# Cross attention and a routed feed-forward layer: expert slots of 256 rows, first product formed turned

## The diff under test

A slot now has 256 rows, as two halves of 128 (`SUBS`), and the fixed count of slots is 39. The first product is formed turned: W1 chunks are the stationary operand, the turned input rows are streamed, 256 columns a matmul, and the result has the inner layer on the partitions, so the eight turnings of it are left out. The bias is added by ScalarE's Gelu, one instruction for each of eight chunks; after each pair of Gelus ScalarE makes the rounded half, and VectorE the rest of it. `b1` and `b2` of all experts stay in SBUF. The W1 halves are loaded once per slot (2 x 1 MB, two slots ahead, from ScalarE's queue); the W2 halves come per expert as before. The second product runs in the same step as the first, and each slot makes two indirect DMAs, one behind the other.

```diff
-REGION = B * P + P
+SUBS = 2
+TROWS = SUBS * P
+REGION = B * P + TROWS
 ROW = D + 2
 
 
 
-SLOTS = (2 * B * P + E * (P - 1) + E - 2) // P
+SLOTS = (2 * B * P + E * (TROWS - 1) + E - 2) // TROWS
...
-LOADED = 10 * 16
+LOADED = 4 * 16
...
+        self.w1_in = [whole.enter_context(nc.semaphore(f"w1_{j}_in")) for j in range(2)]
+        self.w_split = w_split
+
+    def load_first(self, eng, j, row):
+
+        for n, to in enumerate((self.w1_hi, self.w1_lo)):
+            at = slice(j * WIDE, j * WIDE + WIDE)
+            one = row + n if isinstance(row, int) else eng.snap(row + n)
+            eng.dma_start(to[:, at].bitcast(F32), self.w_split[bass.ds(one, 1), :, :].rearrange("a p n -> p (a n)")).then_inc(self.w1_in[j], 16)
 
     def load(self, eng, e):
 
         r = e % RING
         done = e * LOADED
-        eng.dma_start(self.b1[:, r * H:r * H + H], self.b1_src[e:e + 1, :].to_broadcast([P, H])).then_inc(self.came, 16)
-        eng.dma_start(self.b2[:, r * D:r * D + D], self.b2_src[e:e + 1, :].to_broadcast([P, D])).then_inc(self.came, 16)
-        done += 32
-        for n, to in enumerate((self.w1_hi, self.w1_lo, self.w2_hi, self.w2_lo)):
+        for n, to in ((2, self.w2_hi), (3, self.w2_lo)):
...
+                    weights.load_first(sp, 0, 0)
                     weights.load(sp, 0)
...
+            sp.dma_start(weights.b2[:, :].rearrange("p (e n) -> p e n", e=E), b2.rearrange("(a e) n -> a e n", a=1).to_broadcast([P, E, D])).then_inc(b2_in, 16)
...
+            nc.scalar.activation(weights.b1[:, :], b1_ps, ACT.Copy).then_inc(b1_ready, 1)
...
-        h_ps, ht_ps = psum("h_ps", [P, 2, 512]), psum("ht_ps", [P, 2, 4, P])
-        rt_ps, yo_ps = psum("rt_ps", [P, 4, P]), psum("yo_ps", [P, 512])
+        h_ps = psum("h_ps", [P, KH, TROWS])
+        rt_ps, yo_ps = psum("rt_ps", [P, KD, TROWS]), psum("yo_ps", [P, SUBS, 512])
...
+            weights.load_first(sp, 1, from_table(sp, tables.w1_row, 1, (E - 1) * 4))
...
+                for u in range(SUBS):
+                    if not (fixed and s < 1 and u < 1):
+                        pool.wait_ge(added, s * (16 * SUBS) + 16 * u)
+                    pool.wait_ge(y_ready, s * SUBS + u + 2)
+                    if not fixed:
+                        carry(pool, cells[:, 7 + u, :])
+                    pool.indirect_dma_start(
+                        out=sum_dram, out_offset=bass.IndirectOffsetOnAxis(ap=token[:, j, u:u + 1], axis=0),
+                        in_=y[:, j, u, :], in_offset=None, compute_op=ALU.add).then_inc(added, 16)
...
-            def high_hidden(s):
-                for a in range(2):
-                    act.wait_ge(ht_full, 2 * s + a + 1)
-                    nc.scalar.activation(hT_hi[:, 4 * a:4 * a + 4, :], ht_ps[:, a, :, :], ACT.Identity).then_inc(hT_hi_ready, 1)
...
             def gelu(s):
-                for a in range(2):
-                    act.wait_ge(h_biased, 2 * s + a + 1)
-                    nc.scalar.activation(hid[:, 512 * a:512 * a + 512], hid[:, 512 * a:512 * a + 512], ACT.Gelu).then_inc(h_ready, 1)
+                at = from_table(act, tables.b1_at, s, (E - 1) * KH)
+                for m in range(KH):
+                    if m % 2 == 0:
+                        act.wait_ge(h_full, s * (KH // 2) + m // 2 + 1)
+                    i = nc.scalar.activation(hT[:, m, :], h_ps[:, m, :], ACT.Gelu, bias=b1_all[:, bass.ds(at + m, 1)])
+                    if m % 2 == 1:
+                        i.then_inc(h_ready, 1)
+                        act.wait_ge(h_ready, s * (KH // 2) + m // 2 + 1)
+                        nc.scalar.activation(hT_hi[:, m - 1:m + 1, :], hT[:, m - 1:m + 1, :], ACT.Identity).then_inc(hT_hi_ready, 1)
...
+            def load_weights(s, j):
+
+                row = from_table(act, tables.w1_row, s + 2 if isinstance(s, int) else act.snap(s + 2), (E - 1) * 4)
+                weights.load_first(act, j, row)
...
-                high_hidden(s)
                 if more:
                     load(after, 1 - j)
+                if more or s == SLOTS - 3:
+                    load_weights(s, j)
...
-            def low_hidden(s):
-                for a in range(2):
-                    dve.wait_ge(hT_hi_ready, 2 * s + a + 1)
-                    nc.vector.tensor_tensor(hT_lo[:, 4 * a:4 * a + 4, :], ht_ps[:, a, :, :],
-                                            hT_hi[:, 4 * a:4 * a + 4, :].bitcast(F32), ALU.subtract).then_inc(hT_ready, 1)
...
+            def halves(s):
+                for q in range(KH // 2):
+                    part = slice(2 * q, 2 * q + 2)
+                    dve.wait_ge(hT_hi_ready, s * (KH // 2) + q + 1)
+                    nc.vector.tensor_tensor(hT_lo[:, part, :], hT[:, part, :], hT_hi[:, part, :].bitcast(F32), ALU.subtract).then_inc(hT_ready, 1)
+
+            def outputs(s, j, u):
                 if not (isinstance(s, int) and s < 2):
-                    dve.wait_ge(added, s * 16 - 16)
+                    dve.wait_ge(added, s * (16 * SUBS) - 16 * SUBS)
                 dve.wait_ge(b2w_ready, s + 1)
-                dve.wait_ge(yo_full, s + 1)
-                nc.vector.scalar_tensor_tensor(out=y[:, j, :], in0=yo_ps[:, 0:D], scalar=meta[:, bass.ds(s, 1), 0], in1=b2w[:, j, :],
+                dve.wait_ge(yo_full, s * SUBS + u + 1)
+                nc.vector.scalar_tensor_tensor(out=y[:, j, u, :], in0=yo_ps[:, u, 0:D], scalar=meta[:, bass.ds(s, 1), u, 0], in1=b2w[:, u, :],
...
             def step(s, j, more=True):
-                bias_hidden(s)
+                if not (isinstance(s, int) and s == 0):
+                    outputs(s - 1 if isinstance(s, int) else dve.snap(s - 1), 1 - j, 1)
+                halves(s)
                 if more:
                     low_inputs(s + 1 if isinstance(s, int) else dve.snap(s + 1))
-                if not (isinstance(s, int) and s == 0):
-                    outputs(s - 1 if isinstance(s, int) else dve.snap(s - 1), 1 - j)
-                low_hidden(s)
+                outputs(s, j, 0)
...
+                    for u in range(SUBS):
+                        i = tr(rt_ps[:, k, u * P:u * P + P], tile[:, j, u, k * P:k * P + P], ident[:, :])
...
+            def hidden(s, j):
+                pe.wait_ge(weights.w1_in[j], (s // 2 + 1) * 32 if isinstance(s, int) else s * 16 + (32 - 16 * j))
+                pe.wait_ge(rT_ready, s + 1)
+                for m in range(KH):
+                    for k in range(KD):
+                        cols = slice(j * WIDE + k * H + m * P, j * WIDE + k * H + m * P + P)
+                        i = three(h_ps[:, m, :], w1_hi[:, cols], w1_lo[:, cols], rT_hi[:, k, :], rT_lo[:, k, :], k == 0, k == KD - 1)
+                    if m % 2 == 1:
+                        i.then_inc(h_full, 1)
+
...
-                    for k in range(KD):
-                        cols = bass.ds(ats[2 * k + a], 512)
-                        i = three(h_ps[:, a, :], rT_hi[:, k, :], rT_lo[:, k, :], w1_hi[:, cols], w1_lo[:, cols], k == 0, k == KD - 1)
-                    i.then_inc(h_full, 1)
...
-            def transpose_hidden(s):
-
-                for a in range(2):
-                    pe.wait_ge(h_ready, 2 * s + a + 1)
-                    for k in range(4):
-                        i = tr(ht_ps[:, a, k, :], hid[:, (4 * a + k) * P:(4 * a + k) * P + P], ident[:, :])
-                    i.then_inc(ht_full, 1)
...
+                        pe.wait_ge(y_ready, s * SUBS + u)
+                    for k in range(KH):
+                        if u == 0 and k % 2 == 0:
+                            pe.wait_ge(hT_ready, s * (KH // 2) + k // 2 + 1)
+                        rows, cols = slice(u * P, u * P + P), bass.ds(at + D * k, D)
+                        i = three(yo_ps[:, u, 0:D], hT_hi[:, k, rows], hT_lo[:, k, rows], w2_hi[:, cols], w2_lo[:, cols], k == 0, k == KH - 1)
+                    i.then_inc(yo_full, 1)
+
+            def step(s, j, more=True):
+
+                at, needed = registers(s)
+                hidden(s, j)
+                if more:
+                    transpose_inputs(s + 1 if isinstance(s, int) else pe.snap(s + 1), 1 - j)
+                outputs(s, at, needed)
```

More of the change, by code:

```diff
@@ L55 @@
 assert sum(TAIL) == NG
-TILE_BITS = 7
-assert KD * H == KH * D and 1 << TILE_BITS == P
+TILE_BITS = 8
+assert KD * H == KH * D and 1 << TILE_BITS == TROWS
 EPS = 1e-5
@@ L158, in build @@
     sum_dram = nc.dram_tensor("sum_dram", (B * P + P, D), F32).ap()
-    routed_in = nc.dram_tensor("routed_in", (E * REGION + P, ROW), F32).ap()
+    routed_in = nc.dram_tensor("routed_in", (E * REGION + TROWS, ROW), F32).ap()
     w_split = nc.dram_tensor("w_split", (E * 4, P, WIDE), F32).ap()
@@ L168, in build, with __init__ @@
         tables = Tables(keep)
-        tile = keep("tile", [P, 2, ROW], F32)
+        tile = keep("tile", [P, 2, SUBS, ROW], F32)
         tile_in = [whole.enter_context(nc.semaphore(f"tile{j}_in")) for j in range(2)]
-        ring = Ring(nc, whole, keep, w_split, b1, b2)
+        ring = Ring(nc, whole, keep, w_split)
```

(142 more changed lines are left out.)

23 lines of the change are left out of this document (8 added, 15 removed).

## The program it belongs to

```python
logits = jnp.einsum('btd,de->bte', x, Wg) + bg
top2_vals, top2_idx = jax.lax.top_k(logits, 2)
scores = jax.nn.softmax(top2_vals, axis=-1)
combine = jnp.einsum('btk,btke->bte', scores, jax.nn.one_hot(top2_idx, E))
h = jnp.einsum('btd,edh->bteh', x, W1) + b1          # D 256 -> H 1024
h = jax.nn.gelu(h, approximate=False)
y = jnp.einsum('bteh,ehd->bted', h, W2) + b2         # H 1024 -> D 256
out = _layer_norm(x + jnp.einsum('bted,bte->btd', y, combine), gamma, beta)
```

## Where the time went without the edit

| what | value |
|---|---|
| time, median of 3 runs | 1169.35 us (1168.04 to 1172.87) |
| profiled execution: its own time, its span | 1171.5 us, 1169.7 us |
| busy over the span: PE, PEld, DVE, ACT, POOL | 90%, 79%, 58%, 50%, 52% |
| 700 to 800 us: PE, DVE, ACT, POOL busy; granted clock | 100.00, 52.80, 40.69, 39.70 us; 1.00 |
| 700 to 800 us: DMA share and rate | 0.45, 107 GB/s |
| whole span: DMA rate | mean 134 GB/s |

### Its profile

One profiled execution on the slowest core, in us unless ns is written; L12 is line 12 of the kernel. 1 busy time (PEld: TensorE's weight loads), 2 busy tenths in 40 slices (PEclk: granted clock), 3 DMA queues, 4 the chain that ended last, 5 costly groups with the idle time before them and its releaser, 6 DMA issues. The chain is left out here.

```text
span 1169.7 us, 27623 instructions
## 1 busy us (share of the span) xinstructions
PE 1054.1 (90%) x8003; PEld 919.0 (79%) x8004; DVE 683.5 (58%) x1591; ACT 585.9 (50%) x1423; POOL 604.8 (52%) x856
## 2 busy tenths in 40 slices
PE   4999999999999999999924999999999999999920
PEld 3788888888888888888823999998989999999910
DVE  4655666757567666665761555555445555555548
ACT  3766566666666666666512434433334344344314
POOL 1555767686876778767830343443333433434410
PEclk9999999999999999999956999999999999999965
DMA  8324254453524444243465436245545263762243
GB/s 243 136 91 145 75 182 143 145 168 102 183 103 139 166 129 167 77 166 127 141 198 186 116 91 156 36 99 148 164 132 144 41 169 74 182 212 36 34 156 143
DMA packets 97016, 156.28 MB, mean 134 GB/s; under 512 B 12880, under 2 KB 63440, under 8 KB 96976
## 3 DMA queue, kind: packets, MB, share of 16 engines
q1 hardware_dynamic: 73168, 128.36, 33.6%
q0 software_dynamic: 13296, 17.77, 8.4%
q10 hardware_dynamic: 10512, 9.65, 3.0%
HBM read 90.52 MB, written 65.22 MB: 133 GB/s over the span
## 5 line engine op out<-in xcount | busy, mean ns | idle before, releaser
L611 POOL TENSOR_TENSOR probs<-probs,row_rec 128x512 f32<-128x512 f32 x128 | 132.4, 1040 | 120.7 <-DVE row_rec L829 120.6
L1318 ACT ACTIVATE hid<-hid 128x512 f32<-128x512 f32 x142 | 89.8, 632 | 174.1 <-DVE hid L1380 174.1
L695 ACT ACTIVATE probs<-s_ps,neg_max 128x128 f32<-128x128 f32 x512 | 147.2, 386 | 42.9 <-DVE neg_max L892 42.9
L1447 PE MATMUL yo_ps<-w_hi,hT_hi 128*128 x568 | 165.1, 291 | 2.8 <-issue 1.7
L892 DVE TENSOR_REDUCE neg_max<-s_ps 128x4 f32<-128x512 f32 x128 | 82.4, 686 | 143.2 <-PE s_ps L1042 143.0
L1449 PE MATMUL yo_ps<-w_hi,hT_lo 128*128 x568 | 159.5, 281 | 0.0
L1448 PE MATMUL yo_ps<-w_lo,hT_hi 128*128 x568 | 159.2, 280 | 0.0
L207 POOL TENSOR_TENSOR cells<-cells 128x1 f32<-128x1 f32 x194 | 37.7, 194 | 228.0 <-DMA sum_dram<-y,token 105.7
L1313 ACT ACTIVATE hT_hi<-ht_ps 128x512 fp32r<-128x512 f32 x142 | 77.1, 595 | 118.9 <-PE ht_ps L1484 118.9
L1380 DVE TENSOR_TENSOR hid<-h_ps,b_all 128x512 f32<-128x512 f32 x142 | 98.2, 692 | 61.7 <-PE h_ps L1449 44.4
L1275 POOL DMA_INDIRECT sum_dram<-y,token x71 | 113.6, 1600 | 39.0 <-issue 31.6
(11 more groups left out here) (192 smaller groups left out, 2647.6 us busy)
## 6 DMA issues: line engine op xcount, KB each, us to landing
stage<-in_L_ffn_W SPq DMA_DIRECT2D x16, 1024.0 KB, 6.4
w_split<-piece_hi SPq DMA_DIRECT2D x64, 256.0 KB, 2.3
w_split<-piece_lo SPq DMA_DIRECT2D x64, 256.0 KB, 2.4
w_hi<-w_split SPq DMA_DIRECT2D x32, 512.0 KB, 3.4
w_lo<-w_split SPq DMA_DIRECT2D x32, 512.0 KB, 3.9
tile<-routed_in ACTq DMA_DIRECT2D x69, 129.0 KB, 2.1
tokens<-in_x SPq DMA_DIRECT2D x8, 512.0 KB, 3.5
x_bo<-in_x SPq DMA_DIRECT2D x8, 512.0 KB, 3.8
```

The costliest lines, as they stand in the source:

```text
L611: pool.tensor_tensor(probs[:, m % 2, a, :, :], probs[:, m % 2, a, :, :], row_rec[:, a, :].unsqueeze(2).to_broadcast([P, GB, P]), ALU.mult) ...
L695: last = nc.scalar.activation(probs[:, m % 2, a, b, :], s_ps[:, a, b, :], ACT.Exp, bias=neg_max[:, a, b:b + 1])
L1318: nc.scalar.activation(hid[:, 512 * a:512 * a + 512], hid[:, 512 * a:512 * a + 512], ACT.Gelu).then_inc(h_ready, 1)
L1447: mm(out, a_hi, b_hi, start=start, stop=False)
```

## Expected

TensorE was taken to bound the expert stage: 39 x 11.7 = 455 us against 470 us, 15 us shorter; giving back 4 us for ScalarE and 3 us for padding, load and scatter made about 1161 us, range 1145 to 1200.

## Measured

New time over old: 1.0602, so slower.

The changed kernel takes 1240.48 us (median of 4 runs, 1237.18 to 1246.81) against 1169.98 us before (4 runs): a ratio of 1.0602, 95% interval 1.0574 to 1.0631. It is 6% slower, where 1161 us was forecast. The profiled execution has a span of 1237.0 us, 67.3 us more than before.

The account below looks back on a forecast made before the run.

Parts of the forecast that it names:

- TensorE bounds the expert stage: Expert stage: TensorE's matmuls follow without a gap; removing inner turnings takes it from 470 to 455 us, 15 us shorter.
- the 462 us reckoned with what was given back: Expert stage after the change: 39 x 11.7 = 455 us, plus 4 us for ScalarE and 3 us for padding, load and scatter.
- the 6.6 us reckoned: Old slot of 128 rows on TensorE: matmuls, 0.79 us of inner turnings and two input turnings, near 6.6 us.
- The gain of 57 us: Expert stage: gain set aside because the fixed count becomes 78 halves instead of 71, leaving 15 us.
- ScalarE keeps up: Behind TensorE: ScalarE needs 1.33 us per pair of chunks, TensorE 1.41 us; only the last pair may hold TensorE.
- the 4 us given back for it: Allowance in the total for the last pair of chunks holding TensorE some tenths of a microsecond: 4 us.
- A scatter lands in 3.9 us: Indirect DMAs into the sum: each lands in 3.9 us and must land before the next starts.
- the slot leaves 5.8 us for each: Time for each scatter in a new 11.7 us slot: 5.8 us.
- The slower case: W1 traffic stretches a scatter to 6.5 us, scatters set the slot at 13 us, kernel about 1206 us; slower had chance 0.30.
- About 180 GB/s more traffic: First weights loaded once per slot, 2 MB each 11.7 us: about 180 GB/s above a quiet stretch.

## Looking back

### Why the prediction was wrong

The main cause of the measured outcome: the change reads W1 again in every slot, 2 MB each, and an indirect DMA into the sum (a scatter) that meets those reads lands late. The 59 of 78 that had one of them under way in the first 3.7 us after their issue took 6.94 us on the mean, and 33 of these over 7 us; the 19 others took 3.85 us. Each scatter waits for the one before, so 78 of them, at 7.0 us with the gap to the next issue, take 545.6 us and set the end. The same stretch took 479.1 us before, and these 66.5 us are the loss. With the reload taken away the kernel took 1161.7 us; with the reload kept but the scatters in two chains that do not wait for each other, 1162.7 us. Either way the loss is gone, so it takes both, the reads and the chain. With the reload added to the old kernel as unread traffic the time rose to 1236.7 us, but 28.0 us of that are TensorE's waits for the old kernel's own weights, delayed by the same traffic.

Step by step:

- *TensorE bounds the expert stage, and loses the eight inner turnings, so that the path gets about 15 us shorter and the kernel takes 1161 us.* Where TensorE did bound, with the reads or the single chain taken away, the kernel took 1161.7 and 1162.7 us. That the figure is so near to 1161 us is partly luck, as two misses cancel: a new slot measured 12.14 us there, not 11.7, and the stage 470.5 us, not the 462 us reckoned with what was given back; but an old slot also took more than the 6.6 us reckoned (479.1 us over 71 is 6.75), the stage 9 us more than 470 us. (The gain of 57 us that 71 halves would have had comes out nearer 55 us by the same terms; nothing hangs on it.) In the changed kernel itself the premise failed: TensorE was off the path, and the chain of waits that ended last had 37% of the span in scatters and 1% in matmuls.
- *ScalarE keeps up, at 1.33 us for a pair of chunks.* A pair measured 0.84 us for two Gelus (129.1 us busy for 154 pairs) and 0.63 us for the rounded half, 1.47 us, a little more than the 1.41 us in which TensorE makes a pair. With the reads taken away, where TensorE bounds, it cost a pause of about 0.23 us in a slot of 12.14 us. Over 39 slots that is some 9 us, about twice the 4 us given back for it; it is a part of the first of the two misses that cancel.
- *A scatter lands in 3.9 us and the slot leaves 5.8 us for each.* This is the step that failed, twice. The 3.9 us is the median of a kernel whose weights came once per expert; beside a stream that runs in nearly every slot the mean on the chain was 6.2 us. And landing is not the whole cost: 0.8 to 0.9 us pass between a landing and the next issue, so a scatter cost 7.0 us on the mean, more than the 5.8 us. Both could be suspected from the old trace: its landings went up to 7.9 us, VectorE had stood behind a late scatter 10 times, and behind one that landed after 6.6 us the next was issued only 0.96 us later.
- *The slower case, a scatter stretched to 6.5 us, a slot of 13 us, 1206 us.* The mechanism is the one that happened, but a slower time was given only 0.30, the range ended at 1200, below this case's own 1206, and the scatter was sized without that gap: 6.2 us and the gap make 7.0 us, so 2 x 7.0 = 14.0 us a slot, 39 of them 546 us. The 1 us a slot that was missing is 39 us, which is about what lies between 1206 and 1240.
- *About 180 GB/s more traffic.* The reload itself was sized well: between 700 and 800 us the DMA moved 64 GB/s with it taken away and 241 GB/s with it and two chains, at the same pace of TensorE, which is 177 GB/s more. (Against the kernel before the changed kernel's rate rose by 114, from 107 to 221 GB/s.) The traffic did no harm of itself: with two chains TensorE was busy 99.37 of those 100 us. Not the sum of the bytes but what a short transfer waits for among them was the price.

The Trainium skill (DMA: Bandwidth & Descriptors, Issuing engines are not separate DMA queues) says that DMAs issued from different engines share the same DMA engines and interleave. The traces agree: loads issued from ScalarE's queue moved the median landing of GpSimd's scatters from 3.8 us (reload taken away) to 4.9 us, with 33 of 78 over 7 us.

The Trainium skill (DMA: Bandwidth & Descriptors, Queues, rings and completion order) says that a DMA engine turns from one queue to the next only after a whole packet. The run with each load of W1 cut into four agrees in part: for the same 88.4 MB the packets that the profile counts on ScalarE's queue went from 17072 to 49040, the landings over 7 us on the chain fell from 31 to 20 and their mean from 8.86 to 7.80 us, and the kernel took 1216.7 us. What makes up the rest of the delay stays open.

### What to carry to other kernels

Where transfers wait for each other, multiply: number of links times (landing plus gap to the next issue), with the landing taken under the traffic that the change adds and not from a quiet trace. Look at the longest landing and at who already waited for one, not at the median. A stream for which no engine stands can still cost 6% through a short transfer that is waited for; a second, independent chain took the whole loss away here (1162.7 us against 1240.5 us), though these runs left half the sum out.

### What the runs showed of the hardware

- The scatter's landing has two levels in the changed kernel: 40 of 78 took 3.6 to 5 us, 33 took 7 to 10.8 us, and only 5 lie between. All 33 had a load of W1 under way in the first 3.7 us after their issue (one issued 10 ns behind a load's issue took 9.71 us); the 19 that had none took 3.85 us on the mean. Some that met a load landed early all the same (4.78 us at 742.96 us).
- Two scatters under way at a time land later each (9.1 and 7.0 us against 4.9 us) and still give more per unit of time: 78 of them in 470 us, 6.0 us each, at a pace that TensorE set there, against 7.0 us one at a time.
- In the changed kernel TensorE paused for 3.37 us until 801.40 us, made steps of 256 columns in 0.12 us up to 802.10 us, and then took 0.21 us a step up to 805.49 us. The granted clock was 0.50 there, the lower of its two levels (1.2 and 2.4 GHz). Over 100 us the granted clock fell as low as 0.90. TensorE was off the path there.
